# Self-attention on TensorE by way of DRAM, and experts over tokens sorted into 39 blocks, in a decoder layer

## The diff under test

The kernel is written anew in three parts. In the first, 22 steps run over the tiles in seven stages. The q, k, v of a tile are stored to DRAM and loaded back so that a partition holds a head and one of eight tokens (`qkv_g`); TensorE transposes them, multiplies 128x128 blocks of q by k for 8 tokens with 16 heads each, and only the blocks on the diagonal (`s_all[t::T8, :, H * t:H * t + H]`) are stored and loaded back as scores `s_n` of a token per partition. Softmax runs there; the probabilities go by DRAM into the diagonal blocks of `p_diag`, TensorE multiplies them by v, and the result goes by DRAM once more into `attn`. At the end of a step the transposes of x1 and the q projection stand ahead of the cross scores. In the first part each token is also scattered into one row for each of its two experts.

In the second part 39 blocks of 128 rows, each of one expert, are loaded, transposed, put through that expert, and scattered to `d_y` by token. In the third the two rows of each token are loaded and summed with its weights, and the last norm follows. The loops are unrolled, the experts' matmuls read their weights at a register's offset, and the two rounds of weights preparation sit in the last steps. The core of the new code (the old kernel's lines are not shown as removed here):

```diff
+PITCH = B * P + P
+ZROW = E * PITCH
+BLOCKS = 2 * B + E - 1
+TRASH = 2 * B * P
...
         def tiles(j):
 
+            return [j - k if 0 <= j - k < B else None for k in range(7)]
...
+            def step(j):
+                tP, tQ, tA, tB, tC, tD, tF = tiles(j)
+                if tA is not None:
+                    sp.wait_ge(p_stored, 16 * tA + 16)
+                    hold(sp, avs_done, tA)
+                    if tA == 0:
+                        sp.wait_ge(c_diag, 1)
+                    for t in range(T8):
+                        sp.dma_start(p_diag[t::T8, :, H * t:H * t + H],
+                                     d_p[NG * t:NG * t + NG].rearrange("g t h -> t g h")).then_inc(p_loaded, 16)
+                if tP is not None:
+                    sp.wait_ge(qk_out, tP + 1)
+                    sp.wait_ge(v_out, tP + 1)
+                    hold(sp, g_loaded, 16 * tP)
+                    sp.dma_start(d_qkv.rearrange("h n d -> n h d"), qkv).then_inc(qkv_stored, 16)
+                if tQ is not None:
+                    for m in range(2):
+                        sp.wait_ge(s_out[m], 2 * tQ + 2)
+                    hold(sp, s_loaded, 16 * tQ)
+                    for t in range(T8):
+                        sp.dma_start(d_s[NG * t:NG * t + NG].rearrange("g h t -> h g t"),
+                                     s_all[t::T8, :, H * t:H * t + H]).then_inc(s_stored, 16)
+                if tP is not None:
+                    sp.wait_ge(qkv_stored, 16 * tP + 16)
+                    hold(sp, avs_done, tP - 2)
+                    sp.dma_start(qkv_g[tP % 3][:, 0:3 * D].rearrange("p (m f) -> p m f", m=3),
+                                 d_qkv.rearrange("(m h) (t g) d -> (h t) m (g d)", m=3, g=NG)).then_inc(g_loaded, 16)
+                    if tP + 1 < B:
+                        sp.wait_ge(xT_split, 2 * tP + 2)
+                        sp.dma_start(xT_in[:], xT[tP + 1]).then_inc(xT_loaded, 16)
+                if tB is not None and tB + 1 < B:
+                    sp.wait_ge(r1_done, tB + 1)
+                    sp.dma_start(x_in[:], x[tB + 1]).then_inc(x_loaded, 16)
+                if tQ is not None:
+                    sp.wait_ge(s_stored, 16 * T8 * (tQ + 1))
+                    hold(sp, s_subbed, tQ)
+                    sp.dma_start(s_n[:], d_s).then_inc(s_loaded, 16)
+                if tA is not None:
+                    sp.wait_ge(attn_g_out, tA + 1)
+                    hold(sp, attn_loaded, 16 * tA)
+                    sp.dma_start(d_attn.rearrange("h (t g) d -> (h t) g d", g=NG), attn_g[:]).then_inc(attn_stored, 16)
+                if tB is not None and tB + 1 < B:
+                    sp.wait_ge(kv2_done, tB + 1)
+                    sp.dma_start(ctxT_in[:], ctxT[tB + 1]).then_inc(ctxT_loaded, 16)
+                if tA is not None:
+                    sp.wait_ge(attn_stored, 16 * tA + 16)
+                    hold(sp, attnT_done, tA)
+                    sp.dma_start(attn[:].rearrange("n (h d) -> n h d", d=HD),
+                                 d_attn.rearrange("h n d -> n h d")).then_inc(attn_loaded, 16)
+                if tQ is not None:
+                    sp.wait_ge(p_done, tQ + 1)
+                    hold(sp, p_loaded, 16 * T8 * tQ)
+                    sp.dma_start(d_p, p_t[:]).then_inc(p_stored, 16)
...
+            for i in range(BLOCKS):
+                if i == 0:
+                    sp.wait_ge(wgu_hid, KC)
+                    sp.wait_ge(wgu_lod, KC)
+                if i >= 3:
+                    sp.wait_ge(b_tr, i - 2)
+                    sp.wait_ge(b_dest, i - 2)
+                row = sp.value_load(row_i[0:1, i:i + 1], min_val=0, max_val=ZROW)
+                sp.dma_start(xb[i % 3][:], d_rows[bass.ds(row, P)]).then_inc(xb_loaded[i % 3], 16)
+            for i in range(3):
+                sp.wait_ge(y_scattered[i], 16 * (BLOCKS // 3))
+            for g in range(4):
+                for k in range(2):
+                    at = k * B * P + g * (B // 4) * P
+                    sp.dma_start(y_in[g][:, k], d_y[at:at + (B // 4) * P].rearrange("(t p) d -> p t d", p=P)
+                                 ).then_inc(y_loaded[g], 16)
+            for t in range(B):
+                sp.wait_ge(f_o, t + 1)
+                sp.dma_start(out[t], o_sb[t % 4]).then_inc(o_stored[t % 4], 16)
...
+                if tQ is not None:
+                    pe.wait_ge(qTs_out, tQ + 1)
+                    if j >= 5:
+                        pe.wait_ge(exp_done, SG * count(j, 4))
                     else:
+                        hold(pe, attnT_out, count(j, 3))
+                        hold(pe, r1_done, count(j, 3))
+                        hold(pe, attn_g_out, count(j, 2))
+                        for m in range(2):
+                            hold(pe, s_out[m], 2 * tQ)
+                    for c in range(KC):
+                        for r in range(2):
+                            for b in range(NB):
+                                at = P * (2 * c + r)
+                                ins = nc.tensor.matmul(SS[b][:, at:at + P], qTs[QR * b:QR * b + QR, r, c],
+                                                       kTs[QR * b:QR * b + QR, c], start=True, stop=True,
+                                                       tile_position=(QR * b, 0))
+                                if c == KC - 1 and r == 1:
+                                    ins.then_inc(s_done, 1)
...
+                if tA is not None:
+                    pe.wait_ge(p_loaded, 16 * T8 * (tA + 1))
+                    if tP is not None:
                         pe.wait_ge(v_out, tP + 1)
+                    else:
+                        pe.wait_ge(r2_done, count(j, 5))
+                    for s in range(SG):
+                        for i in range(GH):
+                            g = GH * s + i
+                            at = 2 * D + HD * g
+                            ins = nc.tensor.matmul(X[3][CW * i:CW * i + CW, P * s:P * s + P],
+                                                   qkv_g[tA % 3][:, at:at + CW], p_diag[:, g],
+                                                   start=True, stop=True, tile_position=(0, CW * i))
+                    ins.then_inc(avs_done, 1)
...
+                if tP is not None:
+                    pe.wait_ge(g_loaded, 16 * tP + 16)
+                    if tB is not None:
+                        pe.wait_ge(kT_out, tB + 1)
+                        pe.wait_ge(v2_out, tB + 1)
+                    else:
+                        pe.wait_ge(qk_out, tP + 1)
+                    for m in range(2):
+                        for c in range(KC):
+                            at = D * m + P * c
+                            ins = nc.tensor.transpose(X[2][:, at:at + P], qkv_g[tP % 3][:, at:at + P], ident[:])
+                    ins.then_inc(tqk_done, 1)
...
+                if tB is not None:
+                    pe.wait_ge(x1_done, tB + 1)
+                    if tD is not None:
+                        pe.wait_ge(ctxnT_out, tD + 1)
+                    else:
+                        hold(pe, x1T_out, tB)
+                    for c in range(KC):
+                        ins = nc.tensor.transpose(X[0][:, P * c:P * c + P], x1[:, P * c:P * c + P], ident[:])
+                    ins.then_inc(x1T_done, 1)
+                    pe.wait_ge(x1T_out, tB + 1)
+                    if tF is not None:
+                        pe.wait_ge(placed, tF + 1)
+                    else:
+                        hold(pe, qT_out, tB)
+                    for m in range(KC):
+                        for c in range(KC):
+                            ins = nc.tensor.matmul(X[1][:, P * m:P * m + P], wq2_sb[:, c, P * m:P * m + P],
+                                                   x1T[:, c], start=(c == 0), stop=(c == KC - 1))
+                    ins.then_inc(q2_done, 1)
+                if tC is not None:
+                    pe.wait_ge(kT_out, tC + 1)
+                    pe.wait_ge(qT_out, tC + 1)
+                    if tB is not None:
+                        pe.wait_ge(attnT_out, tB + 1)
+                        pe.wait_ge(r1_done, tB + 1)
+                    if tA is not None:
+                        pe.wait_ge(attn_g_out, tA + 1)
+                    if tQ is not None:
+                        pe.wait_ge(s_out[1], 2 * tQ + 2)
+                    hold(pe, exp_done, SG * tC)
                     for c in range(KC):
                         for g in range(SG):
+                            ins = nc.tensor.matmul(SS[g][:, D * c:D * c + D], kT[tC % 2][QR * g:QR * g + QR, c],
+                                                   qT[QR * g:QR * g + QR, :, c, :], start=True, stop=True,
                                                    tile_position=(QR * g, 0))
                             if c == KC - 1:
+                                ins.then_inc(x_done, 1)
...
+            for i in range(BLOCKS + 3):
+                if i < BLOCKS:
+                    pe.wait_ge(xb_loaded[i % 3], 16 * (i // 3) + 16)
```

(239 more changed lines are left out.)

1422 lines of the change are left out of this document (597 added, 825 removed).

## The program it belongs to

```python
x = _layernorm(x + attn(x))     # q, k, v = x @ w.T in 16 heads of 16 features
# scores = einsum('bshd,bstd->bsht', q, k) / 4: per token, head against head (16 x 16),
# softmax over t, attn = einsum('bsht,bstd->bshd', weights, v), then @ wo.T
x = _layernorm(x + xattn(x, ctx, mask))
# 16 heads, 128 query tokens against 128 context tokens of the tile; softmax of clipped
# scores, @ Wo.T + bo, residual_scale, and a layer norm of its own
x = _layernorm(x + ffn(x))
# router (256 x 8), softmax, top 2 of 8 experts; each expert: down(silu(gate(x)) * up(x)),
# gate and up 256 x 128, down 128 x 256; sum of the two experts by their weights
```

## Baseline

| | us |
|---|---|
| time, median of 3 runs | 537.57 (537.08 to 541.05) |
| the profiled execution | 539.31 |
| its span in the profile | 537.6 |
| VectorE busy | 467.4 (87%) |
| TensorE busy | 406.0 (76%) |
| GpSimd busy | 373.6 (70%) |
| ScalarE busy | 263.3 (49%) |
| DMA queue of SyncE, share of 16 DMA engines | 8.2% |

### Profiler output for the unedited kernel

How to read it: one execution, slowest core, us unless ns; L and a number is a source line. 1 busy time by engine, 2 the same in 40 slices (tenths; PEclk the granted TensorE clock), 3 DMA queues, 4 the chain that set the end, 5 groups by cost and what they waited for, 6 DMA issues and landing times. The chain is left out here.

```text
span 537.6 us, 9000 instructions
## 1 busy us (share of the span) xinstructions
PE 406.0 (76%) x2500; PEld 314.7 (59%) x2500; DVE 467.4 (87%) x1021; ACT 263.3 (49%) x680; POOL 373.6 (70%) x336
## 2 busy tenths in 40 slices
PE   3332636696978879696969698887969696979985
PEld 2221525485756767484848576674848474757673
DVE  4999998889999999999999999999999999575462
ACT  3132514364555546364645456464646464546453
POOL 2885967959696969879695969697896967361010
PEclk9565758599898979797978889797979698989898
DMA  6610101000010000010100100000000000000000
GB/s 182 261 37 0 30 2 29 2 23 17 2 35 4 29 10 29 10 29 10 29 10 0 39 0 29 10 29 10 29 10 20 10 20 11 4 28 1 11 12 10
DMA packets 11828, 14.29 MB, mean 27 GB/s; under 512 B 2080, under 2 KB 10656, under 8 KB 11552
## 3 DMA queue, kind: packets, MB, share of 16 engines
q1 hardware_dynamic: 11808, 14.05, 8.2%
HBM read 11.95 MB, written 2.10 MB: 26 GB/s over the span
## 5 line engine op out<-in xcount | busy, mean ns | idle before, releaser
L809 POOL TENSOR_TENSOR qk_pr<-qk 128x512 f32<-128x512 f32 x119 | 158.6, 1358 | 12.5 <-ACT qk L592 12.5
L819 POOL TENSOR_TENSOR av_pr<-p_self,v_dt 128x512 f32<-128x512 f32 x122 | 159.9, 1328 | 0.0
L894 DVE TENSOR_REDUCE s_self<-qk_pr 128x32 f32<-128x512 f32 x128 | 84.9, 671 | 5.3 <-POOL qk_pr L809 2.7
L909 DVE TENSOR_REDUCE av_self<-av_pr 128x32 f32<-128x512 f32 x128 | 84.6, 673 | 0.5 <-POOL av_pr L819 0.3
L444 PE MATMUL U<-ex,v 128*17 128x128 f32 x512 | 33.8, 350 | 63.0 <-DVE ex L935 62.9
L834 POOL TENSOR_TENSOR rstd<-ve,neg_half 128x1 f32<-128x1 f32 x16 | 8.8, 551 | 88.2 <-DVE nm L1001 88.2
L935 DVE TENSOR_SCALAR ex<-ex,ex_top 128x512 f32<-128x512 f32 x64 | 64.8, 1034 | 3.4 <-ACT ex L630 3.4
L412 PE MATMUL G<-wd_sb,hidT 128*128 128x256 f32 x256 | 58.2, 380 | 0.8 <-ACT hidT L592 0.8
L444 PEld LDWEIGHTS U<-ex,v 128*17 128x17 f32 x512 | 9.7, 104 | 81.1 <-DVE ex L935 68.1
L412 PEld LDWEIGHTS G<-wd_sb,hidT 128*128 128x128 f32 x256 | 47.3, 190 | 7.3 <-ACT hidT L592 1.5
L592 ACT ACTIVATE cuT<-U 128x512 f32<-128x512 f32 x16 | 9.6, 597 | 53.2 <-PE U L444 53.2
(11 more groups left out here) (177 smaller groups left out, 1259.6 us busy)
## 6 DMA issues: line engine op xcount, KB each, us to landing
xT_in<-xT_dram SPq DMA_DIRECT2D x16, 128.0 KB, 2.4
x_in<-x_dram SPq DMA_DIRECT2D x16, 128.0 KB, 2.4
ctxT_in<-ctxT_dram SPq DMA_DIRECT2D x16, 128.0 KB, 2.1
wgu_in<-wgu_dram SPq DMA_DIRECT2D x1, 2048.0 KB, 7.7
out_dram<-o_sb SPq DMA_DIRECT2D x16, 128.0 KB, 1.7
wd_sb<-wd_dram SPq DMA_DIRECT2D x1, 1024.0 KB, 9.7
wqkv_in<-wqkv_dram SPq DMA_DIRECT2D x2, 384.0 KB, 3.4
wo_sb<-wo_dram SPq DMA_DIRECT2D x2, 256.0 KB, 4.5
```

What stands on the lines that cost most here:

```text
L809: nc.gpsimd.tensor_tensor(*qk_factors(n), ALU.mult).then_inc(qk_prod, step_count(tQ, n, QK_HELP))
L819: nc.gpsimd.tensor_tensor(*av_factors(n), ALU.mult).then_inc(av_prod, step_count(tA, n, AV_HELP))
L894: nc.vector.tensor_reduce(s_self[:, PH * n:PH * n + PH], qk_pr[:, PH * n:PH * n + PH], AX, ALU.add).then_inc(qk_summed, 1)
L909: nc.vector.tensor_reduce(av_self[:, PH * n:PH * n + PH], av_pr[:, PH * n:PH * n + PH], AX, ALU.add).then_inc(av_summed, 1)
```

## Measured

The kernel now needs 39.9% more time.

The changed kernel took 753.41 us (752.06 to 756.86, 4 runs), the kernel before 538.83 beside it: a ratio of 1.3989, interval 1.3912 to 1.4066. The direction was forecast; the time lay just above the range of 555 to 750, and the loss was twice the one forecast (215 us where 102 were expected).

The account below looks back on a forecast made before the run. The prediction took the order of DMAs as the limit: 432 us full steps + 35 short steps + 121 expert blocks + 52 for start loads, routing table and last part = 640 us, range 555 to 750.

Parts of the forecast that it names:

- its sum for a step of the first part: Full step of the first part: 17.2 us loop plus 7 us for small packets and in-order waits, 24 us.
- the issues of the sixteen small transfers: SyncE in each step: eight diagonal loads 3.8 us and eight score stores 3.8 us, each issue 0.47 us.
- A tile of 29 us in the kernel before: Self-attention before: sixteen products of 1358 ns, each followed by a 671 ns sum, make a tile about 29 us.
- Three quarters of the expert matmuls: Expert part: the change was said to take away three quarters of the expert matmuls.
- TensorE and VectorE are no longer the limit; the order of DMAs is: Changed kernel: DMA order limits; SyncE issues about 25 transfers a first-part step, each 0.47 us after the last.
- Softmax with its handovers: End of the step's loop: softmax on VectorE and ScalarE with its handovers takes about 3.3 us.
- 17.2 us for the loop: Closing a first-part step: store issues, diagonal load issues, landings, score load and softmax, 17.2 us with packets for nothing.
- 7 us added for small packets and in-order waits: First-part step: some 12,300 runs of 64 bytes, with in-order waits of the five engines, add 7 us.
- 24 us for 18 steps and 35 for four short ones: First part: 18 full steps of 24 us make 432 us; four short ones make 35 us.
- The 39 blocks of one expert each: Expert part: six matmuls 1.8 us, with transposes and down projection about 3.1 us a block, 121 us for 39.
- Routing table 12 and last part 31: Routing table between the parts 12 us; last part with y loads, sums, norm and stores 31 us.
- The way to the other side: 64-byte packets hide behind SyncE's issues: step 17.2 us, kernel about 518 us; chance of faster by over 1% 0.14.

## Looking back

### Why the loss was foreseen and its size was not

The main cause. The changed kernel takes 753.4 us because it replaces work that lay side by side with work in a line. Its attention steps, with four trips through DRAM, last 29.0 us each, as long as a tile of the kernel before. There the same addition on VectorE starts 322.4 us apart after eleven tiles, 29.3 each:

```profile
125.07 0.42 DVE L944 TENSOR_TENSOR r<-G,x2c 128x256 f32<-128x256 f32 x1
...
447.46 0.41 DVE L944 TENSOR_TENSOR r<-G,x2c 128x256 f32<-128x256 f32 x1
```

So taking the products off GpSimd and VectorE gained nothing: the steps end at 554 us, 16 later than the whole kernel before. And routing table, experts and last norm, which the kernel before did inside those 29 us, now follow for 196 us.

Runs show each part. The saved expert matmuls had been nearly free: the kernel before with most of them left out took 524.7 us instead of 538.9, 14 less, with its tile still at 29.2 us. The trips through DRAM and the engines' fixed order around them hold the step: with half of the small score and probability transfers left out (and with them half of the self-attention), contiguous q, k, v stores, a later split of x and six destination buffers the step was 19.9 us, and the changed kernel took 557.5 us. Two of these four edits leave the computation as it is: the later split alone gave 39 us, the six buffers alone 52.

The step of the prediction that failed is its sum for a step of the first part, 24 us where the middle ones took 30.4, and in it above all the issues of the sixteen small transfers, 7.6 us where 14.3 were measured.

Point by point:

- A tile of 29 us in the kernel before, from sixteen products of 1358 ns with a sum of 671 ns behind each: the 29 is right (29.3), the working isn't. Sixteen products make 21.7 us on GpSimd; what fills the tile is VectorE, at 95% between 89 and 400 us. "Three quarters of the expert matmuls" fall away: 39 blocks for 128 pairs of tile and expert, 70%.
- "TensorE and VectorE are no longer the limit; the order of DMAs is": right as far as busy time goes, and half right as to the path. Busy time of VectorE fell by 183 us and no engine is busy above 54%; leaving four of eight score stores and four of eight probability loads out of each step gave 45 us. But SyncE's waits for what TensorE's chain delivers then grew by 2.5 us a step, which took back nearly all that the four loads had given.
- Each issue on SyncE at 0.47 us, 16 small ones for 7.6 us: this term was mis-sized, and it is the largest miss. In nine middle steps (159 to 433 us) eight loads took 5.5 us and eight stores 8.8 on the mean, 14.3 together. The 0.47 came from transfers of long rows on a quiet queue; one of 256 runs of 64 bytes costs 0.6 to 0.7, and the first one behind the q, k, v store of 6144 runs costs 3.9. With that store contiguous the kernel took 707.2 us. The Trainium skill ("DMA: Bandwidth & Descriptors", section "Issuing engines are not separate DMA queues") says that the time a sequencer needs to start a DMA is usually small relative to the DMA itself. In this trace it isn't for small ones: eight loads of 16 KB take 5.85 us to issue, 0.73 each, a third of the 2.2 us that one takes to land. Here the measurement decides.
- Softmax with its handovers at 3.3 us: right, from 339.73 to the store at 343.06. The landings were taken at 1.7 and 2.4 and came at 2.1 for the probabilities' store and 3.2 for the scores' load.
- 17.2 us for the loop of stores, loads, landings and softmax that closes a step, and 7 us added for small packets and in-order waits: the middle steps took 13.2 us more than the 17.2. Of these 6.7 are the issues above, so the 7 was near what is left, but the split wasn't foreseen. Packets' own time was no limit: the queue's 33.0% of 16 engines over 750.3 us and 237,328 packets make 16.7 ns a packet, 12.8 us an engine in a step of 29; 40% fewer packets took 2.9 us off a step, by the issue that no longer stalled. What I had not seen in the order was GpSimd's split of the next tile at the head of its step, waiting for a load that SyncE issues after the score stores, with a norm and through it the softmax behind it: the loaded scores were read 7.2 us after their load was issued, of which 3.2 is landing. With the split moved the kernel took 714.3 us.
- 24 us for 18 steps and 35 for four short ones, with the start 476 us to the end of the steps: it was 554. This carries 78 of the missing 110 us.
- The 39 blocks of one expert each, 3.1 us apiece by TensorE's matmuls, 121 us in all: 145.5. TensorE's order allowed a block in 2.06 us, as the run with six destination buffers (701.9 us) shows; what set 3.49 was GpSimd, which overwrote a destination only after the landing of the scatter that it had issued just before. So this term was wrong in its reason, and near only by luck, as two errors went opposite ways.
- Routing table 12 and last part 31: 15 and 35.8.
- The way to the other side, with small packets hidden behind SyncE's issues, a step of 17.2 us and 518 us, did not come: even with half of the small transfers gone the step stays at 19.9.

All four terms of the sum, the steps, the blocks, the table and the last part, came out larger than taken, by 78, 24.5, 3 and 4.8 us; none gave anything back, and so the time left the range.

### What to carry to other kernels

Cost a chain through DRAM by three things: the issue of each transfer on its queue, its landing, and what each engine has in its fixed order ahead of the consumer; a count of packets' own time says little, 12.8 us here in a step of 29. Before removing work from an engine, ask whether anybody waited for it: a sorted-expert part that saves matmuls behind another limit only adds its routing and scatters. And a ring of buffers must be deeper than the lag between an issue and its reuse, or it waits for a landing in each round: four buffers took 3.49 us a block here, six 2.06.

### What the runs showed of the hardware

- A transfer of 256 runs of 64 bytes cost SyncE 0.6 to 0.7 us to issue, and one right behind a transfer of 6144 such runs 3.9 us; with the same bytes in 3 KB runs ahead of them the eight together took 5.1 to 6.3 us instead of 8.3 to 9.6, and with no q, k, v store ahead 5.11.
- The same 384 KB landed in 6.3 us as 64-byte runs and in 2.5 us as 3 KB runs.
- An indirect scatter of 128 rows kept GpSimd for 0.98 us and landed after 2.6.
- In the kernel before, TensorE with fewer matmuls was granted 0.728 of full speed and not 0.842, and its other matmuls took longer: their groups sum to 411 us of busy time where they had summed to 354.
